# Mixed attention and expert kernel on eight cores: a reordered opening, with x's third pair of tiles issued ahead of the query weights

**Profile.** How to read it: one execution, slowest core, us unless ns; L and a number is a source line. 1 busy time by engine, 2 the same in 40 slices (tenths; PEclk the granted TensorE clock), 3 DMA queues, 4 the chain that set the end, 5 groups by cost and what they waited for, 6 DMA issues and landing times.

```text
span 79.3 us, 1730 instructions; the slowest of 8 cores (78.5 to 79.3 us)
## 1 busy us (share of the span) xinstructions
PE 72.8 (92%) x633; PEld 59.1 (75%) x633; DVE 52.3 (66%) x129; ACT 49.5 (62%) x104; POOL 42.4 (53%) x45
## 2 busy tenths in 40 slices
PE   3998599899999989999999999999999999999930
PEld 1333486688978977997897896799979898898810
DVE  0094496989577996939849849575929639872260
ACT  4203459197682999799699399679969676312010
POOL 3048367629999209953933913997199306225000
PEclk9999999999999999999999999999999999999999
DMA  0987999999999999999961000000000000000001
GB/s 8 305 123 261 287 339 324 323 319 314 345 311 331 306 331 352 356 347 283 304 249 46 0 0 0 0 0 8 0 0 8 0 0 0 8 0 0 0 0 66
DMA packets 4439, 12.40 MB, mean 156 GB/s; under 512 B 496, under 2 KB 976, under 8 KB 4432
## 3 DMA queue, kind: packets, MB, share of 16 engines
q1 hardware_dynamic: 4288, 12.16, 48.4%
q10 hardware_dynamic: 144, 0.15, 0.6%
HBM read 12.17 MB, written 0.13 MB: 155 GB/s over the span
## 4 chain that ended last, share of the span: by engine, by line
PE 73%; DVE 8%; DMA 8%; POOL 3%; SPq 2%; issue 1%; ACT 0%; DVEq 0%; POOLq 0%
PE ps L491 12%; PE ps L438 11%; PE ps L343 9%; DMA probs<-xk 8%; PE ps L344 8%; PE ps L345 8%; PE ps L455 6%; PE ps L482 5%; PE ps L505 3%; DVE probs L748 3%; PE ps L389 2%; PE ps L399 2%; PE ps L393 2%; POOL ln_t L854 2%; DVE probs L692 2%
## 5 line engine op out<-in xcount | busy, mean ns | idle before, releaser
L884 POOL TENSOR_TENSOR up_lo<-up_w,up_hi 128x704 fp32r<-128x704 f32 x16 | 27.0, 1702 | 17.8 <-ACT up_hi L648 17.8
L735 DVE TENSOR_REDUCE negmax<-ps 128x1 f32<-128x1024 f32 (+3 forms) x12 | 12.0, 1042 | 4.7 <-PE ps L443 4.7
L491 PE MATMUL ps<-down_w,hid_t 128*128 128x256 f32 (+1 forms) x50 | 12.3, 381 | 0.0
L648 ACT ACTIVATE up_hi<-up_w 128x704 fp32r<-128x704 f32 x16 | 12.1, 789 | 0.0
L343 PE MATMUL ps<-up_hi,xo_hi 128*128 128x352 f32 x32 | 11.3, 354 | 0.0
L345 PE MATMUL ps<-up_hi,xo_lo 128*128 128x352 f32 x32 | 10.3, 323 | 0.0
L344 PE MATMUL ps<-up_lo,xo_hi 128*128 128x352 f32 x32 | 10.3, 321 | 0.0
L491 PEld LDWEIGHTS ps<-down_w,hid_t 128*128 128x128 f32 (+1 forms) x50 | 9.0, 190 | 0.8
L638 ACT ACTIVATE hid_t<-ps 128x384 f32<-128x384 f32 (+1 forms) x9 | 4.1, 457 | 8.3 <-PE ps L482 8.3
L537 PE MATMUL ps<-zeros 128*128 128x512 bf16 x20 | 7.0, 509 | 1.3 <-POOL zeros L845 1.3
L599 ACT ACTIVATE probs<-ps,negmax 128x1024 f32<-128x1024 f32 (+3 forms) x8 | 6.3, 797 | 1.3 <-DVE negmax L735 1.3
(11 more groups left out here) (123 smaller groups left out, 151.0 us busy)
## 6 DMA issues: line engine op xcount, KB each, us to landing
up_w<-w SPq DMA_DIRECT2D x8, 704.0 KB, 16.0
down_w<-w SPq DMA_DIRECT2D x6, 384.0 KB, 16.9
probs<-xk SPq DMA_DIRECT2D x3, 256.0 KB, 6.7
down_w<-w SPq DMA_DIRECT2D x3, 256.0 KB, 12.6
up_w<-w SPq DMA_DIRECT2D x2, 352.0 KB, 8.0
x<-xk SPq DMA_DIRECT2D x1, 256.0 KB, 3.0
wraw<-wk SPq DMA_DIRECT2D x1, 256.0 KB, 5.9
wraw<-wq SPq DMA_DIRECT2D x1, 256.0 KB, 6.8
```

The costliest lines, as they stand in the source:

```text
L491: last = nc.tensor.matmul(bank(B_ACC, E), hid_t[0:m, u % 2, n], down_w[0:m, CHUNK0[u] + n], start=u == 0 and n == 0, stop=m == LAST)
L648: nc.scalar.activation(up_hi[:, u % 2, e], up_w[:, u % SLOTS, e], ACT.Copy).then_inc(s_uphi, 1)
L735: nc.vector.tensor_reduce(negmax[:, c, n[0]:n[-1] + 1], scored(s, c), axis=X, op=ALU.max, negate=True).then_inc(s_max, 1)
L884: pool.tensor_tensor(out=up_lo[:, u % 2, e], in0=up_w[:, u % SLOTS, e], in1=up_hi[:, u % 2, e].bitcast(F32), op=ALU.subtract).then_inc(s_u ...
```

**Old kernel.**

| | before |
|---|---|
| median of 3 runs | 81.56 us |
| the profiled execution's own time | 81.42 us |
| its span on the slowest core | 79.3 us (cores 78.5 to 79.3) |
| granted clock, mean of each core | 0.997 to 1.0 |
| TensorE busy | 72.8 us (92%) |
| VectorE, ScalarE, GpSimd busy | 52.3, 49.5, 42.4 us |
| chain that ended last | PE 73%, DVE 8%, DMA 8%, POOL 3% |
| DMA | 12.40 MB, mean 156 GB/s |

**Reference program.**

```python
xn = layernorm(x)                                   # x: 1024 tokens x 256
q, k, v = xn @ Wq, xn @ Wk, xn @ Wv                 # 8 heads, two score maps each (D = 16), values 2*D wide
o1, o2 = (softmax(causal(q_c @ k_c.T * D**-0.5)) @ v for c in (0, 1))
o = o1 - lam * o2                                   # lam from four small vectors
s = (o * rsqrt(mean(o*o) + eps) * g * (1 - LAMBDA_INIT)).reshape(T, E) @ Wo
score = sigmoid(xn @ gate_w.T)                      # 16 experts, best 4 of the best 2 groups, weights cw
y = sum_e cw[e] * (silu(xn @ w1[e]) * (xn @ w3[e])) @ w2[e]
z = (silu(xn @ sw1) * (xn @ sw3)) @ sw2             # shared expert
out = x + s * silu(y + z)
```

**Change tried.** Six things change together.

- The load of x's third pair of tiles is issued ahead of the load of the query weights.
- The high part of the key weights is copied by VectorE, not by ScalarE.
- The high-by-high products of the keys become a part of their own, `keys_high`; those of the first chunk (tiles of x 0 to 3) stand ahead of unit 0, and the queries stand after the transposes of tiles 1 to 3.
- The logits need the queries' low part no longer, and use another bank (that of unit 0's second half); they stand ahead of the transpose of tile 1.
- Tile 0's transpose, the transposes of tiles 4 to 7 and one key product use other banks.
- The order of the parts on TensorE, ScalarE, VectorE and GpSimd is a new one throughout. The number of products is the same.

```diff
-B_T, B_UP, B_ACC = 4, 5, 7
-B_KEYS = {(0, 0): 4, (0, 1): 0, (1, 0): 1, (1, 1): 2}
+B_OWN, B_T, B_UP, B_ACC = 3, 4, 5, 7
+B_KEYS = {(0, 0): 4, (0, 1): 3, (1, 0): 1, (1, 1): 2}
+B_XT = ((0, 1), (2, 0))
 ORDER = {
     "pe": listed("""
-        zeros 0, zeros 1, zeros 2, zeros 3, x_transposed 0, zeros 4, zeros 5, queries, x_transposed 1, x_transposed 2, zeros 6, x_transposed
-        3, logits, up 0 0, up 0 1, x_transposed 4, x_transposed 5, x_transposed 6, x_transposed 7, keys 0 0, keys 0 1, keys 1 0, keys 1 1,
-        values_in 0, scores 0, hidden_t 0, up 1 0, values_in 1, up 1 1, values_in 2, scores 1, hidden_t 1, up 2 0, down 0, transpose 0 0, up
-        2 1, down 1, transpose 0 1, scores 2, hidden_t 2, up 3 0, up 3 1, transpose 1 0, down 2, transpose 1 1, scores 3, hidden_t 3, up 4
...
+        zeros 0, zeros 1, zeros 2, zeros 3, x_transposed 0, zeros 4, zeros 5, zeros 6, logits, x_transposed 1, x_transposed 2, x_transposed
+        3, queries, keys_high 0 0, keys_high 0 1, up 0 0, x_transposed 4, up 0 1, x_transposed 5, x_transposed 6, x_transposed 7, keys 0 0,
+        keys 0 1, keys_high 1 0, keys_high 1 1, keys 1 0, keys 1 1, hidden_t 0, values_in 0, up 1 0, scores 0, up 1 1, values_in 1,
+        values_in 2, up 2 0, up 2 1, hidden_t 1, scores 1, transpose 0 0, up 3 0, values_in 3, up 3 1, down 0, transpose 0 1, scores 2,
...
     "act": listed("""
-        own, normalise 1, own_keys, queries, lambda, x_transposed 0, logits, normalise 5, wk_parts, normalise 7, x_transposed 1, wv_parts,
+        lambda, own, normalise 1, own_keys, logits, x_transposed 0, normalise 5, normalise 7, queries, wv_parts, x_transposed 1, tanh 0,
...
     "dve": listed("""
-        stats 0, lambda_dots, stats 1, root 0, normalise 3, stats 2, queries, stats 3, root 2, own, root 3, own_keys, normalise 6,
-        x_transposed 0, route_scores, route_groups, x_transposed 1, lambda, keys 0 0, keys 0 1, keys 1 0, keys 1 1, hidden 0, maxima 0 0,
+        stats 0, lambda_dots, stats 1, root 0, wk_parts, own, normalise 3, stats 2, stats 3, root 2, x_transposed 0, root 3, normalise 6,
+        route_scores, lambda, own_keys, x_transposed 1, queries, hidden 0, keys 0 0, keys 0 1, keys 1 0, keys 1 1, route_groups,
...
     "pool": listed("""
-        root 0, normalise 0, root 1, normalise 2, root 2, normalise 4, root 3, wk_lo, bf_masks, wv_lo, split_up 1 0, set_apart 3, set_apart
+        root 0, normalise 0, root 1, normalise 2, wk_lo, root 2, normalise 4, root 3, wv_lo, bf_masks, set_apart 3, split_up 1 0, split_up 1
...
+            sp.dma_start(xn[:, 4:6], xk[2]).then_inc(d_x[2], 16)
             sp.dma_start(wraw[:, 0], wq).then_inc(d_wq, 16)
-            sp.dma_start(xn[:, 4:6], xk[2]).then_inc(d_x[2], 16)
...
             def logits():
                 pe.wait_ge(d_small, 16)
                 pe.wait_ge(s_xot, 1)
-                pe.wait_ge(s_qlo, 1)
                 for kh in range(KH):
-                    last = nc.tensor.matmul(bank(B_ACC, EXPERTS, 2 * P), xo_t[:, kh], gw[:, kh], start=kh == 0, stop=kh == KH - 1)
+                    last = nc.tensor.matmul(bank(B_UP + 1, EXPERTS, HID), xo_t[:, kh], gw[:, kh], start=kh == 0, stop=kh == KH - 1)
...
+            def keys_high(ch, g):
+                dims = slice(g * P, (g + 1) * P)
+                pe.wait_ge(s_wkhi, 1)
+                pe.wait_ge(s_placedhi, 1)
+                if (ch, g) == (0, 1):
+                    pe.wait_ge(s_xolo, 1)
+                if (ch, g) == (1, 0):
+                    pe.wait_ge(s_xlo, KH)
+                if (ch, g) == (1, 1):
+                    pe.wait_ge(s_xlo, KH + 1)
+                for kh in range(KH):
+                    pe.wait_ge(s_xhi, KH * ch + kh + 1)
+                    nc.tensor.matmul(bank(B_KEYS[ch, g]), wk_hi[:, kh, dims], by_chunk(xn_hi, kh, ch), start=kh == 0, stop=False)
...
             def keys(ch, g):
+                pe.wait_ge(s_wklo, 1)
                 for kh in range(KH):
+                    nc.tensor.matmul(bank(B_KEYS[ch, g]), wk_lo[:, kh, dims], by_chunk(xn_hi, kh, ch), start=False, stop=False)
+                pe.wait_ge(s_placedlo, 1)
                 for kh in range(KH):
+                    pe.wait_ge(s_xlo, KH * ch + kh + 1)
+                    last = nc.tensor.matmul(bank(B_KEYS[ch, g]), wk_hi[:, kh, dims], by_chunk(xn_lo, kh, ch), start=False, stop=kh == KH - 1)
...
-            def wk_parts():
-                act.wait_ge(d_wk, 16)
-                nc.scalar.activation(wk_hi[:, :, :], wraw[:, 1], ACT.Copy).then_inc(s_wkhi, 1)
...
+            def wk_parts():
+                dve.wait_ge(d_wk, 16)
+                nc.vector.tensor_copy(wk_hi[:, :, :], wraw[:, 1]).then_inc(s_wkhi, 1)
```

More of the change, by code:

```diff
@@ new lines @@
+        3, queries, keys_high 0 0, keys_high 0 1, up 0 0, x_transposed 4, up 0 1, x_transposed 5, x_transposed 6, x_transposed 7, keys 0 0,
+        keys 0 1, keys_high 1 0, keys_high 1 1, keys 1 0, keys 1 1, hidden_t 0, values_in 0, up 1 0, scores 0, up 1 1, values_in 1,
+        values_in 2, up 2 0, up 2 1, hidden_t 1, scores 1, transpose 0 0, up 3 0, values_in 3, up 3 1, down 0, transpose 0 1, scores 2,
+        hidden_t 2, up 4 0, up 4 1, transpose 1 0, down 1, transpose 1 1, scores 3, hidden_t 3, down 2, transpose 2 0, up 5 0, up 5 1,
@@ L129 @@
+        transpose 2 1, scores 4, transpose 3 0, up 6 0, hidden_t 4, up 6 1, down 3, transpose 3 1, down 4, hidden_t 5, weighted_sum 0 0,
+        scores 5, transpose 4 0, weighted_sum 0 1, up 7 0, up 7 1, transpose 4 1, down 5, transpose 5 0, up 8 0, hidden_t 6, weighted_sum 1
+        0, weighted_sum 1 1, up 8 1, variance, hidden_t 7, down 6, hidden_t 8, down 7, spread, down 8, output 0, output 1
     """),
     "act": listed("""
-        own, normalise 1, own_keys, queries, lambda, x_transposed 0, logits, normalise 5, wk_parts, normalise 7, x_transposed 1, wv_parts,
@@ L132 @@
[L132 to L135, removed]
@@ L136 @@
-        5 1, transpose 2 1, split_up 6 0, split_up 6 1, hidden_t 4, exponentials 4 0, transpose 3 0, tanh 5, exponentials 4 1, values_in 3,
-        split_up 7 0, split_up 7 1, transpose 3 1, split_up 8 0, hidden_t 5, tanh 6, exponentials 5 0, exponentials 5 1, transpose 4 0,
-        hidden_t 6, tanh 7, transpose 4 1, split_up 8 1, transpose 5 0, hidden_t 7, tanh 8 0, tanh 8 1, hidden_t 8
+        lambda, own, normalise 1, own_keys, logits, x_transposed 0, normalise 5, normalise 7, queries, wv_parts, x_transposed 1, tanh 0,
@@ new lines @@
+        keys 0 0, split_up 1 0, keys 0 1, keys 1 0, split_up 1 1, keys 1 1, hidden_t 0, split_up 2 0, split_up 2 1, split_up 3 0, values_in
+        0, tanh 1, exponentials 0 0, exponentials 0 1, values_in 1, split_up 3 1, tanh 2, values_in 2, hidden_t 1, split_up 4 0, transpose 0
+        0, exponentials 1 0, exponentials 1 1, values_in 3, tanh 3, split_up 4 1, transpose 0 1, split_up 5 0, hidden_t 2, exponentials 2 0,
+        exponentials 2 1, transpose 1 0, tanh 4, split_up 5 1, transpose 1 1, split_up 6 0, hidden_t 3, exponentials 3 0, exponentials 3 1,
@@ L139 @@
+        transpose 2 0, tanh 5, transpose 2 1, split_up 6 1, split_up 7 0, transpose 3 0, exponentials 4 0, hidden_t 4, exponentials 4 1,
+        transpose 3 1, split_up 7 1, tanh 6, hidden_t 5, split_up 8 0, split_up 8 1, transpose 4 0, exponentials 5 0, exponentials 5 1, tanh
+        7, transpose 4 1, transpose 5 0, hidden_t 6, tanh 8 0, tanh 8 1, hidden_t 7, hidden_t 8
     """),
     "dve": listed("""
-        stats 0, lambda_dots, stats 1, root 0, normalise 3, stats 2, queries, stats 3, root 2, own, root 3, own_keys, normalise 6,
@@ L142 @@
-        x_transposed 0, route_scores, route_groups, x_transposed 1, lambda, keys 0 0, keys 0 1, keys 1 0, keys 1 1, hidden 0, maxima 0 0,
-        maxima 0 1, route_experts, route_weights, combine 0, hidden 1, maxima 1 0, maxima 1 1, combine 1, hidden 2, maxima 2 0, maxima 2 1,
-        combine 2, hidden 3, maxima 3 0, maxima 3 1, combine 3, hidden 4, maxima 4 0, maxima 4 1, hidden 5, combine 4, maxima 5 0, maxima 5
-        1, hidden 6, combine 5, hidden 7, heads_out 0, l_eps, heads_out 1, squares, hidden 8 0, variance, hidden 8 1, factors, spread
+        stats 0, lambda_dots, stats 1, root 0, wk_parts, own, normalise 3, stats 2, stats 3, root 2, x_transposed 0, root 3, normalise 6,
@@ new lines @@
+        route_scores, lambda, own_keys, x_transposed 1, queries, hidden 0, keys 0 0, keys 0 1, keys 1 0, keys 1 1, route_groups,
+        route_experts, route_weights, maxima 0 0, maxima 0 1, hidden 1, combine 0, hidden 2, maxima 1 0, maxima 1 1, combine 1, hidden 3,
+        maxima 2 0, maxima 2 1, combine 2, hidden 4, maxima 3 0, maxima 3 1, combine 3, hidden 5, maxima 4 0, maxima 4 1, combine 4, hidden
+        6, maxima 5 0, maxima 5 1, combine 5, hidden 7, l_eps, heads_out 0, heads_out 1, squares, hidden 8 0, variance, hidden 8 1, factors,
@@ L146 @@
+        spread
     """),
     "pool": listed("""
```

(40 more changed lines are left out.)

**After the run.** The edit cost 0.84% of the run time.

The kernel after takes 82.32 us (median of 10 runs, 82.00 to 84.52) against 81.47 us before (10 runs): the ratio is 1.0084, 95% interval 1.0059 to 1.0110. It is slower by 0.85 us, where 80.6 us was forecast.

What follows compares the result with a forecast made beforehand. The prediction took TensorE to set the end from about 15.6 us on. It summed 81.56 - 1.3 (gain at the keys' end) + 0.4 (new waits) = 80.7, likeliest 80.6 us, with 79.7 to 81.9 in 8 of 10 cases.

Steps and rivals of the forecast that it cites:

- That TensorE bounds the kernel and gains only where it idles or multiplies zeros: From about 15.6 us on, TensorE sets the end; with equally many products, the change can win only in the opening.
- The gain of 1.3 us for the whole kernel: At the end of the keys: 0.94 us of first-chunk key products already done, plus about 0.4 us.
- I take off about 0.4 us for waits that the new order makes: About 0.4 us lost to VectorE's key-weight copy before tile 3's normalisation, the queries' late low part and GpSimd's first splits.
- the places named: VectorE copying key weights before tile 3 is normalised; the queries' low part late, GpSimd's first splits behind it; about 0.4 us.
- The way to the other side that was named: Later query parts or scores 1 delay attention; TensorE dry 1.5 to 2 us, mid or end; 82.1 us; slower by over 0.5%: 0.17.
- The third pair's earlier load: In the opening, it lets the last tiles' normalisations end sooner, so the last transposes should not wait; no separate size.

**Why the prediction was wrong.**

**The main cause.** The kernel got slower, 82.32 against 81.47 us, because the new orders put VectorE's small routing operations beside GpSimd's splits of the expert weights, where before they fell into GpSimd's pauses (the last of them 3.60 us long). Beside GpSimd's work VectorE's operations with two inputs in SBUF, or of the `tensor_scalar` kind, wait: one on 128x16 numbers took 1.81 us instead of 0.23, five of them together 3.1 us more than before. The maxima of step 0 start 26.01 us into core 0 instead of 24.31, unit 1's hidden part comes late, TensorE stands still for 1.17 us ahead of unit 2, and the stretch behind the keys grows from 54.94 to 56.28 us. With GpSimd's splits of units 1 to 3 all but left out, and every order kept, the kernel took 80.58 us (0.9853 of before, 0.9814 to 0.9892). With one half unit's high part made about 6 us earlier by ScalarE in the kernel before, so that GpSimd's split of it fills a pause, and no other order changed, it took 82.09 us (1.0067, 1.0041 to 1.0093). With the routing alone put back in its old places in the kernel after it took 86.70 us at best, in part at a lower granted clock: ScalarE, which makes the high parts earlier in the new order, had closed GpSimd's pause there too.

**That TensorE bounds the kernel and gains only where it idles or multiplies zeros: right.** On core 0 the keys end 1.33 us earlier, as the sum of 1.3 us said, and no idle is recorded before the last transposes.

**The gain of 1.3 us for the whole kernel: right on cores whose first tiles land early, too large for the slowest.** The kernel's time is that of the slowest core, and on the median core the keys end only 0.45 us earlier. With the old opening the keys end at 21.0 us (mean) on 9 cores where the statistics of x's first pair start before 4.3 us, and at 20.8 on 7 where they start later: there an early first tile gains nothing. With the new opening it is 20.0 us on 22 such early cores and 20.7 on 26 late ones (the cores of two profiled kernels with the old opening, and of six with the new one or one load's place changed in it). I read this so: the new opening starts from the first tile with hardly a wait in it, and so passes on what that load loses; no run here moves the landing of that load to show it. VectorE's normalisation of tile 3 adds to this on some cores: beside GpSimd's low part of the key weights it took 1.49 us on core 5 after, 0.40 us on core 0. The opening with the orders of before behind the keys took 81.38 us, only 0.9968 of before (0.9942 to 0.9995).

**The failed step: "I take off about 0.4 us for waits that the new order makes".** Behind the keys 1.34 us are lost on core 0 and 1.40 us on the median core, and not at the places named: GpSimd's first splits, which were to come late, start at 18.72 us on core 0 against 18.85 before, and no idle of over 0.2 us is recorded between the end of the keys and scores 0 there. The other term was mis-sized as well. By the median core the sum is 0.45 us gained and 1.40 lost, where 1.3 and 0.4 were put, so about 1.0 us of the miss lies in the waits and 0.85 us in the gain. The routing's move ahead of the maxima was in the diff and was not priced at all. From its rows before it would have seemed to cost some 2.2 us of VectorE, 0.85 for the groups and 1.33 for the rest. At that price it would have ended at about 23.5 us, ahead of the end of scores 0, which the maxima need (24.07 us), and would have cost next to nothing; beside a busy GpSimd it lasts 4.7 us. The price of an operation was taken as fixed, wherever it is put.

**The way to the other side that was named** had later query parts, or scores 1 standing behind both halves of unit 2, push the attention back, TensorE run dry for 1.5 to 2 us and the kernel at 82.1 us. The time is nearly that, and TensorE ran dry for 1.17 us in the middle, but by another cause; slower by over 0.5% had been given a chance of 0.17. For scores 0 the place behind more of TensorE's work was not it: put ahead of unit 1, they start 0.77 us earlier and the maxima no earlier. Scores 1 were not held by unit 2 either: they start at 31.91 us, right behind VectorE's combination of step 0 (31.85 us), which the late maxima had pushed back.

**The third pair's earlier load:** with the two loads put back in their old order the kernel took 82.10 us (1.0038 of before, 1.0000 to 1.0076), the keys as far behind the first pair as in the kernel after. No share of the gain is shown to come from it.

**What to carry to other kernels.**

Before small VectorE operations are moved, look at what GpSimd does at the new place: those with two SBUF inputs, and `tensor_scalar`, can last as long as GpSimd's operation or its whole run there, whatever their size (0.22 us became 7.06). A pause of GpSimd under a chain of such operations is worth keeping, and an engine that runs ahead (here ScalarE, with the high parts) can close it. When the waits of an opening are packed away, ask which load's spread over the cores now reaches the end.

**What the runs showed of the hardware.**

- Which VectorE operations wait for GpSimd: beside its work, `tensor_scalar` on 128x16 took 1.81 us for 0.23, `tensor_tensor` with both inputs in SBUF 0.54 for 0.17, `scalar_tensor_tensor` with two inputs in SBUF 0.61 for 0.17 and 0.71 for 0.22, while the 8-maxima, the reduction and the reciprocal kept 0.16 to 0.19 us, and the low part of the keys, with one input in PSUM, 0.69 us before and after. Over the eight cores of all nine profiled kernels the routing's `scalar_tensor_tensor` took 0.55 us or more each of the 48 times that GpSimd was at work as it began, and at most 0.18 us the other 24 times. The Trainium skill, page "SBUF — State Buffer", section "Who interferes with whom", says that VectorE's operations with two SBUF inputs, beside a GpSimd operation that reads SBUF, and those in a two-port mode contend with GpSimd for a shared pair of ports, and that the one that comes second is fully blocked; the traces agree in every one of these.
- How long they wait: the same page of the Trainium skill, in the same section, speaks of the whole instruction. That fits the 1.81 us after about as well as a record can show it: they run from 24.29 to 26.10 us, GpSimd's first split from 24.34 to about 26.04; it does not fit 5.68 us beside splits of 1.7 us, or 7.06 us that end within 0.01 us of the end of a gapless run of GpSimd operations. Here the measurement decides: an operation can wait for all that is left of a run. Why it gets in between two operations on seven cores (1.24 to 1.27 us) and not on the eighth (5.68 us), in one execution of one program, stays open.
- Cutting GpSimd's operations up (1.70 us into pieces, none of them shorter than 0.56 us) gives VectorE no sure gap: with the splits of units 1 and 2 in four pieces each, the kernel took 91.22 us at best, for 82.32.
- With the routing put back alone, seven cores had TensorE idle for 2.52 to 2.57 us at the same place: behind it the granted clock fell from 1.00 to 0.50 on five of them and stayed at 1.00 on two.
